# Silu of q and k on ScalarE, a block-diagonal key state and new instruction orders in a four-layer kernel

## What was changed

In the gated slots, q and k are written by ScalarE's Silu straight from PSUM; the tanh step and VectorE's two steps `qs` and `ks` are gone, and `q_t` has a buffer for each sequence. `q_own`, its mask and GpSimd's step `qs` are gone. `state_k` is block-diagonal over the heads (cleared once by GpSimd, one buffer for both sequences); step `H` on ScalarE becomes two parts of four instructions of 32 partitions each. In `L`, each chunk's q meets the states of all heads in one product of 256 columns, in place of four of 64 columns. `QSCALE` loses the factor 1/4. The order lists of all five engines and the banks are written anew for the whole kernel. Here the start of the lists, where the gated slots lie (the rest is reordered in the same way), and the code:

```diff
 ORDERS = {
     "sync": """
-        x0.load g0.load x1.load s0.load c0.load m0.load m0.hot c0.out c1.out c0.end""",
+        x0.load g0.load x1.load m0.load s0.load c0.load m0.hot c0.out c1.out c0.end""",
     "gpsimd": """
-        x0.set g0.set g0.zero0 g0.zero1 g0.ni g1.ni g0.qs m0.set g1.qs g0.to0 g0.to1 g0.no m0.ni g1.to0 g1.to1 g1.no
+        x0.set g0.set g0.zero0 g0.zero1 g0.zero2 g0.ni g1.ni m0.set g0.to0 g0.to1 g0.no m0.ni g1.to0 g1.to1 g1.no
...
     "scalar": """
-        g0.xt g0.vf0 g0.vf1 g0.q g0.k g0.ln g0.kt g0.ga g0.G0 g0.G1 g1.xt g0.D g1.vf0 g1.vf1 g1.ln g0.H g0.st0 g0.st1
-        g1.ga g1.q g1.k g0.eL0 g0.eL1 g1.G0 g1.G1 g0.pt0 g0.pt1 g1.D g1.kt g0.sv g1.sv g1.H g0.ont g1.eL0 g1.eL1 g0.y
-        g1.pt0 m0.set g1.st0 g1.st1 g1.pt1 m0.xt m0.le m0.fi0 m0.fi1 m0.fi2 m0.fi3 m0.sl0 m0.sl1 g1.ont m0.fi4 m0.sl2
...
+        g0.xt g0.vf0 g0.vf1 g0.ln g0.k g0.q g0.ga g0.G0 g0.G1 g0.kt g1.xt g0.D g1.vf0 g1.vf1 g0.st0 g1.ln g0.H0 g0.H1
+        g0.st1 g1.k g0.eL0 g1.ga g0.eL1 g1.kt g1.G0 g1.G1 g0.pt0 g0.pt1 g1.q g1.D g0.sv g1.sv g1.H0 g1.H1 g0.ont
+        g1.eL0 g0.y c0.set g1.eL1 g1.pt0 m0.set g1.st0 g1.st1 g1.pt1 m0.xt m0.le m0.fi0 m0.fi1 m0.fi2 m0.fi3 m0.fi4
...
     "tensor": """
-        g0.xt@0 g0.vf0@6 g0.vf1@4 g0.k@3 g0.q@2 g0.A@0 g1.xt@6 g0.kt@7 g0.G0@7 g0.G1@4 g0.D@5 g0.U@6 g1.vf0@4 g1.vf1@0
-        g0.st0@2 g0.st1@3 g1.q@6 g0.H@7 g0.L0@4 g0.L1@5 g1.k@7 g1.G0@0 g1.G1@1 g1.D@2 g0.pt0@7 g0.pt1@0 g1.kt@3
-        g0.B0@4 g0.B1@6 g1.A@0 g1.U@4 g0.o0@6 g1.st0@7 g0.o1@0 g1.H@1 g1.L0@2 g1.L1@1 m0.set@0 g0.ont@6 g1.st1@5
-        g0.y@6 g1.pt0@4 g1.pt1@0 g1.B0@1 g1.B1@3 g1.o0@7 m0.xt@6 g1.o1@5 m0.lg@0 m0.ua0@1 m0.ua1@2 m0.ua2@3 m0.ua3@4
...
+        g0.xt@0 g0.vf0@6 g0.vf1@4 g0.k@3 g0.q@2 g0.G0@1 g1.xt@0 g0.A@4 g0.G1@3 g0.kt@2 g0.D@4 g0.U@5 g1.vf0@2 g1.vf1@0
+        g0.st0@7 g0.st1@4 g1.k@5 g0.H@6 g0.L0@2 g0.L1@3 g1.kt@7 g1.G0@0 g1.q@1 g1.G1@2 g0.pt0@6 g0.pt1@7 g1.D@5
+        g0.B0@3 g0.B1@6 m0.set@0 g1.A@1 g1.U@6 c0.set@5 g0.o0@1 g0.o1@2 g1.H@3 g1.L0@4 g1.L1@1 g0.ont@6 g0.y@7
+        g1.st0@6 g1.st1@4 g1.pt0@3 g1.pt1@7 g1.B0@5 g1.B1@0 g1.o0@2 g1.o1@3 m0.xt@4 m0.lg@7 m0.ua0@6 m0.ua1@5 m0.ua2@4
...
     "vector": """
-        x0.set g0.set g0.ni g0.si g1.ni g1.si g0.qs g0.ks g0.zf0 g0.zf1 g0.gl s0.mask g0.wr0 g0.wr1 g0.mA0 g0.mA1 g0.S
-        g1.zf0 g1.zf1 g1.gl g0.wo g0.dL0 g0.dL1 g1.ks g0.pk0 g0.pk1 g1.qs g1.wr0 g1.wr1 g0.mB0 g0.mB1 g1.mA0 g1.mA1
-        g1.S g0.to0 g0.to1 g1.dL0 g0.so g1.dL1 g1.pk0 g0.no g1.pk1 g0.ao m0.ni g1.mB0 m0.si g1.mB1 g1.to0 g1.to1 m0.rs
...
+        x0.set g0.set g0.ni g0.si g1.ni g1.si g0.zf0 g0.zf1 g0.gl g0.mA0 g0.mA1 g0.wr0 g0.wr1 g0.S g1.zf0 g1.zf1 g0.wo
+        g1.gl g0.dL0 g0.dL1 g0.pk0 g0.pk1 s0.mask g1.wr0 g1.wr1 g0.mB0 g0.mB1 g1.mA0 g1.mA1 g1.S g0.to0 g0.to1 g1.dL0
+        g0.so g1.dL1 g1.pk0 g0.no g1.pk1 g0.ao g1.mB0 m0.ni g1.mB1 m0.si s0.set g1.to0 g1.to1 m0.rs m0.ro0 m0.ro1
...
@@ -1081,7 +1081,7 @@
     CH = 64
     PER_TILE = P // CH
     CHUNKS = SEQ // CH
-    QSCALE = -float(HK) ** -0.5 / 4
+    QSCALE = -float(HK) ** -0.5
     NORM = 8.0
     assert M == 64 and HK == 32 and PAIRS == 2 and PER_TILE == 2
 
@@ -1097,28 +1097,25 @@
         for name, shape in (
             ("k_t", [P, SEQ]), ("kv", [P, TILES, 2, D]),
             ("keep", [P, TILES, SLOTS]), ("write", [P, TILES, SLOTS]), ("write_t", [P, TILES, PAIRS, P]),
-            ("state", [P, CHUNKS, PAIRS, 2 * HK]), ("state_k", [P, CHUNKS - 1, M]),
+            ("q_t", [P, SEQ]), ("state", [P, CHUNKS, PAIRS, 2 * HK]),
             ("state_v", [P, CHUNKS - 1, PAIRS, 2, HK]), ("a_sb", [P, H, TILES, CH]),
             ("p_t", [P, TILES, PAIRS, P]), ("b_sb", [P, 2, TILES, PAIRS, CH])):
             halves.setdefault(name, []).append(sb(f"{name}{g}", shape))
-    k_t, kv, keep, write, write_t, state, state_k, state_v, a_sb, p_t, b_sb = (halves[n] for n in (
-        "k_t", "kv", "keep", "write", "write_t", "state", "state_k", "state_v", "a_sb", "p_t", "b_sb"))
-    q_own = sb("q_own", [P, TILES, H, P])
+    q_t, k_t, kv, keep, write, write_t, state, state_v, a_sb, p_t, b_sb = (halves[n] for n in (
+        "q_t", "k_t", "kv", "keep", "write", "write_t", "state", "state_v", "a_sb", "p_t", "b_sb"))
+    state_k = sb("state_k", [P, CHUNKS - 1, H, M])
     w_q, w_k, w_o = sb("w_q", [P, D]), sb("w_k", [P, D]), sb("w_o", [P, D])
     w_vf = sb("w_vf", [P, D + SLOTS])
     norm_w = sb("norm_w", [P, 1])
     causal = sb("causal", [P, P])
     causal_b = sb("causal_b", [P, CH])
     causal_q = sb("causal_q", [P, CH])
-    in_head = sb("in_head", [P, H])
     sum_from_mid = sb("sum_from_mid", [P, P])
     early = sb("early", [P, P])
     between = sb("between", [P, TILES, CHUNKS - 1])
     pre, post = ln_bufs(sb, "pre"), ln_bufs(sb, "post")
     xn = sb("xn", [P, TILES, D])
     xn_t = sb("xn_t", [P, SEQ])
-    tanh_q, tanh_k = ([t[:, 2 * n:2 * n + 2, :, :].rearrange("p h j t -> p (h j t)") for t in a_sb] for n in range(2))
-    q_t = sb("q_t", [P, SEQ])
     abs_z = sb("abs_z", [P, 2, SLOTS])
     gate = sb("gate", [P, TILES, SLOTS])
     gate_log = sb("gate_log", [P, TILES, SLOTS])
@@ -1146,12 +1143,10 @@
     consts_ready = sem("consts_ready")
     pre_var, pre_rstd, xn_ready = sem("pre_var"), sem("pre_rstd"), sem("xn_ready")
     post_var, post_rstd = sem("post_var"), sem("post_rstd")
-    tanh_done = sem("tanh_done")
     abs_done, exp_z_done, log_done, gates_done = sem("abs_done"), sem("exp_z_done"), sem("log_done"), sem("gates_done")
     gate_log_ready, write_ready = sem("gate_log_ready"), sem("write_ready")
     shifted_ready, exp_done, p_ready = sem("shifted_ready"), sem("exp_done"), sem("p_ready")
     state_ready, state_v_ready = sem("state_ready"), sem("state_v_ready")
-    q_own_ready = sem("q_own_ready")
     o_var_ready, o_rstd_ready, on_ready = sem("o_var_ready"), sem("o_rstd_ready"), sem("on_ready")
     x_done = c.slots_done
     LOADS = 5 + H
@@ -1175,20 +1170,13 @@
             pool.wait_ge(zeros_ready, 1)
         if name == "zero":
 
-            pool.memset(state_v[n][:, :, :, :, :], 0.0).then_inc(zeros_ready, 1)
+            if n < 2:
+                pool.memset(state_v[n][:, :, :, :, :], 0.0).then_inc(zeros_ready, 1)
+            else:
+                pool.memset(state_k[:, :, :, :], 0.0).then_inc(zeros_ready, 1)
             pool.wait_ge(zeros_ready, n + 2)
         if name == "ni":
             rstd(pool, c, pre[g], pre_var, pre_rstd, g)
-        if name == "qs":
-
-            pool.wait_ge(taken["q"], g + 1)
-            pool.wait_ge(consts_ready, 1)
-            wait_past(pool, filled["L"], g, 2, 0)
-            for h in range(H):
-                pool.tensor_tensor(q_own[:, :, h, :], q_t[:, :].rearrange("p (j t) -> p j t", j=TILES),
-                                   in_head[:, h:h + 1].unsqueeze(2).broadcast_to([P, TILES, P]), ALU.mult)\
-                    .then_inc(q_own_ready, 1)
-                pool.wait_ge(q_own_ready, H * g + h + 1)
         if name == "to":
             two = slice(2 * n * H, 2 * (n + 1) * H)
             pool.wait_ge(o_var_ready, 2 * g + n + 1)
@@ -1213,13 +1201,9 @@
             wait_past(act, filled["vf"], g, 2, 0)
             take(xn_t[:, :], ps())
         if name == "q":
-            wait_past(act, taken["q"], g, 1, 0)
-            act.wait_ge(filled["q"], g + 1)
-            act.activation(tanh_q[g % 2], ps(), ACT.Tanh, scale=0.5).then_inc(tanh_done, 1)
+            take(q_t[g % 2][:, :], ps(), ACT.Silu)
         if name == "k":
-            wait_past(act, taken["k"], g, 1, 0)
-            act.wait_ge(filled["k"], g + 1)
-            act.activation(tanh_k[g % 2], ps(), ACT.Tanh, scale=0.5).then_inc(tanh_done, 1)
+            take(k_t[g % 2][:, :], ps(), ACT.Silu)
         if name == "kt":
             take(kv[g % 2][:, :, 0, :], ps().rearrange("p (j d) -> p j d", j=TILES))
         if name == "vf":
@@ -1249,7 +1233,16 @@
             wait_past(act, state_ready, g, 1, 0)
             take(decay[:, :, :], ps()[:, 0:16].rearrange("p (a i) -> p a i", a=PAIRS)[:, :, 0:CHUNKS - 1], ACT.Exp)
         if name == "H":
-            take(state_k[g % 2][:, :, :], ps()[:, 0:(CHUNKS - 1) * M].rearrange("p (i m) -> p i m", m=M), scale=QSCALE)
+            act.wait_ge(filled["H"], g + 1)
+            act.wait_ge(zeros_ready, 4)
+            wait_past(act, filled["L"], g, 2, n - 1)
+            part = ((0, 3), (3, CHUNKS - 1))[n]
+            for h in range(H):
+                rows = slice(h * HK, (h + 1) * HK)
+                ins = act.activation(state_k[rows, part[0]:part[1], h, :],
+                                     ps(0)[rows, part[0] * M:part[1] * M].rearrange("p (i m) -> p i m", m=M),
+                                     ACT.Copy, scale=QSCALE)
+            ins.then_inc(taken["H"], 1)
         if name == "st":
             take(write_t[g % 2][:, 2 * n:2 * n + 2, :, :], ps().rearrange("p (j a t) -> p j a t", j=2, a=PAIRS))
         if name == "eL":
@@ -1274,8 +1267,8 @@
             take(y[:, :, :].rearrange("p j d -> p (j d)"), ps())
 
```

(96 more changed lines are left out.)

71 lines of the change are left out of this document (16 added, 55 removed).

## The computation

```python
q = _swish((x @ Wq).reshape(b, t, H, K)); k = _swish((x @ Wk).reshape(b, t, H, K))
v = (x @ Wv).reshape(b, t, H, V)
f = jax.nn.log_sigmoid((x @ Wf).reshape(b, t, H, M)) / 8.0
s = 1.0 - jnp.exp(f)
def step(carry, inp):                      # scan over 512 tokens
    ge = jnp.exp(g_t)
    hk = hk * ge[:, :, None, :] + k_t[..., :, None] * s_t[..., None, :]
    logits = jnp.einsum('bhk,bhkm->bhm', q_t * scale, hk)
    p = jax.nn.softmax(logits, axis=-1)
    hv = hv * ge[..., :, None] + s_t[..., :, None] * v_t[..., None, :]
    o_t = jnp.einsum('bhm,bhmv->bhv', p, hv)
o = o * rsqrt(mean(o * o) + 1e-5) * g_norm_w
return o.reshape(b, t, H * V) @ Wo
```

## Where the time went without the edit

| | before |
|---|---|
| time, median of 3 | 330.66 us (330.56 to 331.29) |
| the profiled execution: its time, its span on the slowest core | 328.59 us, 326.9 us |
| spans of the 8 cores | 323.6 to 326.9 us |
| busy, TensorE matmul (PE) | 289.4 us, 89% |
| busy, TensorE weight load (PEld) | 175.0 us, 54% |
| busy, VectorE (DVE) | 231.8 us, 71% |
| busy, ScalarE (ACT) | 166.0 us, 51% |
| busy, GpSimd (POOL) | 44.2 us, 14% |
| chain that ended last, by engine | PE 73%, DVE 18%, ACT 3%, issue 3%, POOL 2% |
| TensorE busy in 0 to 10, 10 to 80, 80 to 170 us | 0.82, 59.50, 89.90 us |

### Its profile

One profiled execution on the slowest core, in us unless ns is written; L12 is line 12 of the kernel. 1 busy time (PEld: TensorE's weight loads), 2 busy tenths in 40 slices (PEclk: granted clock), 3 DMA queues, 4 the chain that ended last, 5 costly groups with the idle time before them and its releaser, 6 DMA issues.

```text
span 326.9 us, 6356 instructions; the slowest of 8 cores (323.6 to 326.9 us)
## 1 busy us (share of the span) xinstructions
PE 289.4 (89%) x2354; PEld 175.0 (54%) x2354; DVE 231.8 (71%) x614; ACT 166.0 (51%) x295; POOL 44.2 (14%) x47
## 2 busy tenths in 40 slices
PE   0769898967999999999999999999999999998360
PEld 0448687946644666565565665454454745244240
DVE  5475699698655953987479999996877974513754
ACT  1382782251257345454570147666583859993240
POOL 4175005411301400011000011000000001100211
PEclk9975898787599999979999999999999999998956
DMA  4555100000000000000000000000000000000011
GB/s 110 144 101 118 45 2 5 4 0 3 0 0 2 0 0 3 0 2 0 0 1 3 0 1 2 0 2 0 2 2 1 3 0 2 0 2 0 0 35 32
DMA packets 11882, 5.13 MB, mean 16 GB/s; under 512 B 4318, under 2 KB 11825, under 8 KB 11852
## 3 DMA queue, kind: packets, MB, share of 16 engines
q1 hardware_dynamic: 11852, 4.72, 6.3%
HBM read 4.11 MB, written 0.52 MB: 14 GB/s over the span
## 4 chain that ended last, share of the span: by engine, by line
PE 73%; DVE 18%; ACT 3%; issue 3%; POOL 2%; POOLq 0%; DVEq 0%
PE psum L670 14%; PE psum L945 12%; PE psum L929 9%; PE psum L958 9%; PE psum L690 6%; DVE sa_maxima L1035 5%; PE psum L1306 2%; PE psum L1436 2%; PE psum L678 2%; PE psum L1338 1%; PE psum L1314 1%; PE psum L1448 1%; DVE me_hidden L765 1%; PE psum L965 1%; PE psum L1397 1%
## 5 line engine op out<-in xcount | busy, mean ns | idle before, releaser
L1035 DVE TENSOR_REDUCE sa_maxima<-psum 128x1 f32<-128x512 f32 x128 | 78.7, 681 | 11.7 <-PE psum L929 11.5
L886 ACT ACTIVATE sa_probs<-psum 128x512 f32<-128x512 f32 x128 | 66.2, 619 | 23.0 <-PE psum L945 20.7
L929 PE MATMUL psum<-sa_k,sa_q 32*128 32x512 f32 x256 | 62.9, 621 | 0.0
L945 PE MATMUL psum<-sa_q,sa_k 32*128 32x512 f32 x256 | 57.5, 621 | 0.0
L670 PE MATMUL psum<-me_xn_t,weights_up 128*128 128x512 f32 (+1 forms) x104 | 51.3, 637 | 0.1
L929 PEld LDWEIGHTS psum<-sa_k,sa_q 32*128 32x128 f32 x256 | 27.8, 183 | 13.7 <-issue 11.4
L945 PEld LDWEIGHTS psum<-sa_q,sa_k 32*128 32x128 f32 x256 | 24.9, 183 | 16.5 <-issue 13.8
L670 PEld LDWEIGHTS psum<-me_xn_t,weights_up 128*128 128x128 f32 (+1 forms) x104 | 19.6, 201 | 22.6 <-issue 20.5
L958 PE MATMUL psum<-sa_probs,sa_v_one 128*32 128x512 f32 x256 | 30.4, 598 | 0.0
L757 DVE SCALAR_TENSOR_TENSOR me_both<-psum,weights_up_bias,me_first 128x512 f32<-128x512 f32 (+1 forms) x26 | 19.1, 748 | 14.2 <-PE psum L670 5.4
L626 ACT ACTIVATE me_first<-psum,weights_up_bias 128x512 f32<-128x512 f32 (+1 forms) x26 | 17.5, 683 | 22.3 <-PE psum L670 17.8
(11 more groups left out here) (257 smaller groups left out, 421.5 us busy)
## 6 DMA issues: line engine op xcount, KB each, us to landing
weights_up<-in_L_ffn_w SPq DMA_DIRECT2D x2, 704.0 KB
...
```

The costliest lines, as they stand in the source:

```text
L886: act.activation(probs[:, unit % UNITS, n % BLOCKS, :], c.banks.at("s", "b", n, g), ACT.Exp)\
L929: pe.matmul(claim(), q[rows, g, i // SIDE, j * P:(j + 1) * P], k[rows, g, i, :], start=True, stop=True)\
L945: pe.matmul(ps, k[rows, g, i, kb * P:(kb + 1) * P], q[rows, g, i // SIDE, :], start=True, stop=True)\
L1035: dve.tensor_reduce(maxima[:, g, i // SIDE, j, place:place + 1], c.banks.at("s", "a", n, g), AX.X, ALU.max)\
```

## Measured

New time over old: 0.9912, so faster.

| | before | after |
|---|---|---|
| time, median | 330.68 us (7 runs) | 327.8 us (7 runs) |
| ratio, 95% interval | | 0.9912 [0.9891, 0.9933] |
| profiled execution: its time, its span | 328.59 us, 326.9 us | 327.18 us, 325.5 us |
| busy PE, PEld | 289.4, 175.0 us | 280.6, 165.9 us |
| busy DVE, ACT, POOL | 231.8, 166.0, 44.2 us | 231.2, 175.6, 35.1 us |

The kernel is 0.9% faster, 2.9 us. Some executions, whatever the kernel, ran one die at a lower clock and took longer (one of the seven after: 351.17 us); the ratios leave them out, and where the profile of a run was such an execution (Tanh in place of Silu), only its times are used.

What follows compares the result with a forecast made beforehand. No engine alone bounds the first 80 us, TensorE the rest; 1 us from TensorE and 2 to 3 us from VectorE and earlier output, less 1 to 2 us on ScalarE, make about 2 us less: 328.3 us, range 323.5 to 333.5.

Steps and rivals of the forecast that it cites:

- The sum: Whole kernel: 1 us from TensorE, 2 to 3 us from VectorE and earlier output, 1 to 2 us given back on ScalarE.
- After that the kernel is bound by TensorE, whose work there stays; only its order is new.: Stages after the first 80 us: TensorE bounds the kernel with unchanged work; the sum has no term for them.
- The new order brings sequence 0's output ahead of sequence 1's states and logits, so the experts start earlier.: Gated slots: sequence 0's output comes earlier and so do the experts; counted with VectorE's removed work as 2 to 3 us.
- the 2 to 3 us that the sum had for VectorE and the earlier output: Gated slots: four VectorE instructions removed, 2.7 us, partly on the path of q and k, plus sequence 0's earlier output.
- ScalarE's added work: Gated slots: table loads and state copies, mostly where ScalarE was already 90% busy, mainly delay sequence 1 beside the experts.
- ScalarE's additions: Gated slots: 5.1 us of table loads, some 2 us more copying for each sequence; 1 to 2 us given back.
- The product with the state: Gated slots, TensorE: 28 records of 256 columns replace 112 of 64; 3.5 us if column halves overlap, 1 us saved.
- frees nothing directly: Gated slots, GpSimd: removing 10.1 us of masked copies gains nothing directly, as they finished long before the logits needed them.

## Afterwards

### Why the prediction was right, and where its reasons were wrong

The forecast was 328.3 us, with 323.5 to 333.5 as its range, and faster; measured were 327.8 us against 330.68, ratio 0.9912 [0.9891, 0.9933]. Time and sign were right. The sum behind them was not: it put the gain into the gated slots and nothing into the later stages, and it is the other way round. The later stages brought 6 to 8 us that the sum did not have, and the gated slots lost some 5 us where it had a gain of about 2; that the net came out near the forecast is luck.

**Main cause.** The gain comes from the new orders of the later stages. With the old gated slots and only the new later orders the kernel took 322.96 us against 330.55, ratio 0.9749 [0.9687, 0.9812]; the rest of the change, which is the rewritten gated slots with the new places of the masks and loads, gives some 5 us of this back (0.9912 less 0.9749 is 1.6%). Before, the first score product of the attention came as the experts' last up product ended (163.2 us both), and VectorE's maxima, 681 ns for each of 128 blocks of scores, made 54% of the chain of work that ended last, from 160 to 192 us. The new order starts the scores 16.2 us ahead of that last product, so the maxima run while TensorE has the experts' products, and their share of that chain is 6.7%. On every core 37 of the 128 maxima are done when the experts end, before 27; ten of them are 6.8 us, and the rest of the attention is 6.8 us shorter (105.0 in place of 111.8). Two kernels with the new later orders and the old gated slots have 37 as well, and one with the old later orders and the new gated slots has 27. That the later orders bring the gain is shown; that it is the earlier scores within them is read from these counts and the chain, as no run moved the scores alone.

**"After that the kernel is bound by TensorE, whose work there stays; only its order is new."** This step failed: it put the later stages at nothing. TensorE was shown busy for 29.45 of 30 us from 160 to 190 us before, but that busy time was not all work: from 155 to 195 us 81 records of the score products took 18.8 us, after 91 of them 18.4 us, and all 211 matmul records 39.45 us, after 234 of them 39.71, at full granted clock in both. The chain by line, not the busy share, told who set the pace, and it stood on the page: 5% of the whole span on the maxima, 2% after.

**"The new order brings sequence 0's output ahead of sequence 1's states and logits, so the experts start earlier."** Wrong, and with it the 2 to 3 us that the sum had for VectorE and the earlier output. Sequence 0's output projection moved from 65.0 to 71.3 us and the experts' start from 81.8 to 87.4. In both kernels TensorE's list has sequence 1's logits (`g1.L0 g1.L1`) in front of sequence 0's output projection (`g0.y`), and VectorE's list a piece of them (`g1.dL0`) in front of the scaling of sequence 0's output (`g0.so`). In the chain of the kernel after that scaling (the last line) follows sequence 1's logits:

```profile
67.25 1.02 PE psum L1387 x6
68.27 0.02 issue
68.29 0.70 DVE gs_logit L1553
68.99 0.02 issue
69.02 0.70 DVE gs_top L1556
69.71 0.02 issue
69.74 0.04 DVE gs_logit L1557
69.77 0.57 issue
70.35 0.69 DVE gs_o_sq L1589
```

So what delays sequence 1 delays sequence 0 as well, and with it the experts. The prediction had ScalarE's added work mainly delay sequence 1, beside whose chain the experts would run; that was wrong for the same reason.

**ScalarE's additions.** Their sizes were right: four more table loads of 1.28 us, and 2.87 us in place of 0.53 for a copy of the key state in eight instructions, 2.3 us more where about 2 were forecast. The Trainium skill, page "ScalarE: Activation LUTs", section "What ACT_TABLE_LOAD costs", gives about 1283 ns for the load, which the trace shows, and 1380 ns of drain besides, which it does not: the load starts 0.02 us after the instruction before it ends (42.51 and 42.53 us), and the next instruction 0.01 us behind it. Their weight at the end was put at 1 to 2 us for all of them. The copies alone weigh more: with one instruction for each part of the copy in place of four (which leaves out the states of three heads) the kernel took 325.19 us, 0.8% or 2.6 us below the whole change by medians. The copy stands directly between state and logits, which waited 2.1 us for it, before 0.8 and with the single instructions 1.1. The loads weigh nothing that the kernel's time shows: with Tanh in place of Silu, which needs no extra loads (and leaves out the product with the input), it took 327.57 us (ratio 0.9925), no less. Single cores did get faster, to 314.3 us at a mean granted clock of 0.968 against 319.2 us at best in the whole change; the slowest core stayed at 325 to 326 us and 0.918 to 0.923. So it fits that the slowest core loses in TensorE's clock what the loads would give it, but no run separates the two.

**The product with the state.** 1 us was forecast as saved; 28 records of 256 columns cost 4.3 us in place of 4.6 for 112 of 64, so 0.3 us. The 4.3 us are well under the 7.0 us that 28 such records would take one after another (0.25 us each, half of a 512-column record), which fits that the two column halves overlap, as the prediction assumed; it had put the new products at 3.5 us.

**GpSimd.** That taking out its masked copies of q "frees nothing directly" was wrong in part. Beside them VectorE's two gate instructions of sequence 1 took 2.13 us on the slowest core, after, with GpSimd idle, 1.29 us: 0.84 us. Before and after:

```profile
49.19 2.13 DVE L1536 SCALAR_TENSOR_TENSOR gs_write<-gs_gate,gs_write 128x512 f32<-128x512 f32 x2
...
51.20 1.29 DVE L1516 SCALAR_TENSOR_TENSOR gs_write<-gs_gate,gs_write 128x512 f32<-128x512 f32 x2
```

The second of the two took 1.53 us on seven of the eight cores before; on the eighth, where it also ran beside the copies, 0.69 us, and it was GpSimd's first copy that took longer, 1.97 us in place of 1.36. That fits the Trainium skill, "GPSIMD Engine Reference", section "Specifications", which has the two engines contend for SBUF when the VectorE instruction has two SBUF inputs, as this one has. And a cost was missed: GpSimd's clearing of the block-diagonal state, 1.59 us, stands in front of the first layernorm, and the first transpose comes 1.2 us later. With the clearing moved behind it the kernel took 326.12 us, ratio 0.9884 [0.9855, 0.9913], whose interval overlaps that of the whole change.

**What stays open.** The copies (0.8%) and the clearing (0.3%, within the noise) make up about 3.5 of the 5 us that the gated slots give back, if the two add up. The rest may lie in the place of the attention's masks, the set-up of which is twelve small VectorE instructions. They took 3.7 us in front of sequence 1's gates when moved there in a kernel with the old gated slots and the new later orders: 327.19 us, and 322.96 with them back in the old place (and one set-up step of GpSimd with them). But their return to the old place in the new kernel (326.52 us, 0.989 [0.9852, 0.9928]) could not be told from the whole change.
